# Reordered value products, spread fills and POOL transfers, a fifth expert-weight place and shorter norms in a two-layer gated cross-attention and MoE kernel

**Profile.** How to read it: one execution, slowest core, us unless ns; L and a number is a source line. 1 busy time by engine, 2 the same in 40 slices (tenths; PEclk the granted TensorE clock), 3 DMA queues, 4 the chain that set the end, 5 groups by cost and what they waited for, 6 DMA issues and landing times. The chain is left out here.

```text
span 1305.7 us, 25241 instructions
## 1 busy us (share of the span) xinstructions
PE 1099.6 (84%) x8548; PEld 659.4 (51%) x8548; DVE 784.0 (60%) x1887; ACT 618.0 (47%) x1331; POOL 391.5 (30%) x1038
## 2 busy tenths in 40 slices
PE   3699998899985777787899898979887887888998
PEld 1255444576542665454444444445555655655555
DVE  2578887435764115566787778697657655434343
ACT  1276664554653343455566655655443433532221
POOL 2343333422436013453333314332334322100000
PEclk9999997899987798788898998999989977979999
DMA  8544444563435342556554534524253533101000
GB/s 229 172 137 143 131 121 149 165 193 84 134 108 152 108 150 76 166 154 190 166 150 147 164 118 131 151 88 127 72 158 103 158 104 112 57 13 41 25 9 9
DMA packets 173240, 158.76 MB, mean 122 GB/s; under 512 B 12682, under 2 KB 147210, under 8 KB 173066
## 3 DMA queue, kind: packets, MB, share of 16 engines
q1 hardware_dynamic: 168920, 142.02, 36.5%
q0 software_dynamic: 4192, 15.12, 3.8%
HBM read 91.56 MB, written 67.63 MB: 122 GB/s over the span
## 5 line engine op out<-in xcount | busy, mean ns | idle before, releaser
L1055 ACT ACTIVATE prob<-e_ps 128x512 f32<-128x512 f32 (+1 forms) x768 | 399.4, 580 | 167.8 <-PE e_ps L1570 135.2
L1218 DVE TENSOR_REDUCE nmax<-s_ps 128x1 f32<-128x512 f32 x512 | 327.1, 682 | 124.2 <-PE s_ps L1535 123.6
L1570 PE MATMUL e_ps<-Qst,Kst 75*128 75x256 bf16 x1408 | 250.6, 290 | 13.9 <-DMA Qst<-mrow 9.7
L1535 PE MATMUL s_ps<-Kst,Qst 72*128 72x512 bf16 x512 | 195.0, 407 | 41.0 <-DVE nmax L1218 27.7
L1586 PE MATMUL av_ps<-prob,Vx 128*32 128x256 f32 (+1 forms) x3072 | 219.2, 407 | 0.0
L1570 PEld LDWEIGHTS e_ps<-Qst,Kst 75*128 75x128 bf16 x1408 | 128.9, 102 | 128.4 <-issue 59.0
L1586 PEld LDWEIGHTS av_ps<-prob,Vx 128*32 128x32 f32 x3072 | 85.0, 116 | 91.9 <-issue 51.6
L980 POOL TENSOR_TENSOR mparts<-nmax,zeros 128x8 bf16<-128x8 f32 x128 | 26.7, 209 | 348.2 <-issue 338.1
L1059 ACT ACTIVATE OT<-av_ps 128x256 f32<-128x256 f32 x128 | 49.1, 384 | 162.8 <-PE av_ps L1586 162.4
L1227 DVE TENSOR_REDUCE nmax<-s_ps 128x2 f32<-128x512 f32 x128 | 84.8, 685 | 64.6 <-PE s_ps L1549 62.0
L1223 DVE TENSOR_REDUCE nmax<-s_ps 128x2 f32<-128x512 f32 (+1 forms) x96 | 65.2, 685 | 57.6 <-PE s_ps L1545 57.4
(11 more groups left out here) (189 smaller groups left out, 1672.4 us busy)
## 6 DMA issues: line engine op xcount, KB each, us to landing
q_parts<-qp SPq DMA_DIRECT2D x96, 192.0 KB, 2.4
k_parts<-kp SPq DMA_DIRECT2D x48, 384.0 KB, 3.5
Qst<-q_parts SPq DMA_DIRECT2D x128, 144.0 KB
Kst<-k_parts SPq DMA_DIRECT2D x64, 288.0 KB
k_parts<-kp SPq DMA_DIRECT2D x48, 192.0 KB, 2.6
Kst<-k_parts SPq DMA_DIRECT2D x64, 144.0 KB
ctxT<-in_ctxT SPq DMA_DIRECT2D x16, 256.0 KB, 4.5
FB<-xs_rows SPq DMA_DIRECT2D x22, 128.0 KB, 2.3
```

Of the source, the lines that this page charges most:

```text
L1055: act.activation(prob[:, RING_AT[st] % RING, half * 512:half * 512 + w], e_ps[:, x % EBANKS, 0:w], ACT.Exp).then_inc(e_drained, 1)
L1218: ve.tensor_reduce(nmax[:, g, u, h % GH:h % GH + 1], s_ps[:, c % SBANKS, :], AX.X, ALU.max, negate=True).then_inc(s_drained, 1)
L1535: last = pe.matmul(s_ps[:, c % SBANKS, :], Qst[0:ROWS, par, s, u * P:u * P + P], Ks[0:ROWS, par, s, :], start=True, stop=True)
L1570: last = pe.matmul(o, Ks[0:KROWS, par, h, t * P:t * P + P], Qst[0:KROWS, par, h, :], start=True, stop=not a.rope)
```

**Timings so far.**

| | before |
|---|---|
| median of 3 runs (lowest to highest) | 1306.16 us (1304.36 to 1318.72) |
| profiled execution, its own time | 1307.47 us |
| span of its trace | 1305.7 us |
| granted TensorE clock, mean | 0.923 |
| TensorE matmul busy | 1099.6 us (84%) |
| VectorE busy | 784.0 us (60%) |
| ScalarE busy | 618.0 us (47%) |
| POOL busy | 391.5 us (30%) |
| DMA | 158.76 MB, mean 122 GB/s |

**Reference program.**

```python
x = x + tanh(g_xattn[0]) * L0_xattn(layernorm(x), ctx)       # att0: q from x, k and v from 512 context rows
x = x + tanh(g_ffn[0]) * L0_ffn(layernorm(x))                # m0: 8 experts, the best one of each row, H = 512, relu
def L1_xattn(hidden, ctx):
    x = ln(hidden + mha(hidden, hidden), ln1_g, ln1_b)       # att1: 256 keys
    x = ln(x + mha(x, ctx), ln2_g, ln2_b)                    # att2: 512 keys
    return ln(x + relu(x @ fc1 + b1) @ fc2 + b2, ln3_g, ln3_b)   # f
x = x + tanh(g_xattn[1]) * L1_xattn(layernorm(x), ctx)
def L1_ffn(x):
    x = x + attention(rmsnorm(x, g1), wq, wk, wv, wo)        # att3: rope, causal, 4 k/v heads
    return x + moe(rmsnorm(x, g2))                           # m1: 4 experts, softmax gate, the best two, H = 384, silu
x = x + tanh(g_ffn[1]) * L1_ffn(x)
```

**Patch.**

- WRING, the number of weight places, goes from 4 to 5; the normed rows `zg` that lay behind them move into `FB`, and `rt` moves into `m0_hid`.
- A value product is placed ahead of the last S unit of its slot and no longer behind it.
- The zero fill of `xs_rows`, two transfers of 11 tiles at the start, becomes 22 transfers of one tile each in the bodies 1 to 3; the load of `m0c` is moved into body 0.
- POOL's weight gathers and scatters stand at one position each, and the tiles begin at position 26 (before: 24).
- The gain and shift of the norms are folded into scalar_tensor_tensor, the affine norm's gain taken ahead of the reciprocal deviation; the projection and the norm of att3 are placed earlier, and so are two of its transposes of the maxima (ahead of the k projection), its v projection later.
- The choice of the expert is made in three steps.

```diff
 NT = HALF * SQ // TILE + E0 - 1
-WRING = 4
+WRING = 5
 WCOLS = 2 * H0 + H0 // P + D
...
         it[8] = [("aT", n, None)]
-        it[11] = [("proj", n, None)]
-        it[14] = [("apply", n, None)]
+        it[10 if a.rope else 11] = [("proj", n, None)]
+        it[12 if a.rope else 14] = [("apply", n, None)]
     else:
         it[8] = [("resid", n, None)]
-        it[12] = [("apply", n, None)]
+        it[10] = [("center", n, None)]
+        it[13] = [("apply", n, None)]
     return it
...
         put(n, 14, ("f.stat", i, 0))
-        put(n, 15, ("f.norm", i, None))
-        put(n + 1, 0, ("f.gain", i, None))
-        put(n + 1, 1, ("f.shift", i, None))
+        put(n, 15, ("f.center", i, None))
+        put(n + 1, 0, ("f.scale", i, None))
         put(n + 1, 2, ("f.gate", i, None))
...
         put(n + 1, 8, ("f.rms", i, None))
-        put(n + 1, 10, ("f.gain1", i, None))
         put(n + 1, 11, ("f.nT", i, None))
...
+    put(0, 5, ("m0.const", 0, None))
+    for k in range(2 * NT):
+        put(1, 4 + 2 * k, ("m0.fill", k // NT, k % NT))
     for b in range(B):
         if b % HALF < HALF - 1:
-            for p, kind in ((3, "m0.gate"), (6, "m0.choose"), (9, "m0.rank")):
-                put(b + 2, p, (kind, b, None))
+            put(b + 2, 3, ("m0.gate", b, None))
+            for k in range(3):
+                put(b + 2, 5 + k, ("m0.choose", b, k))
+            put(b + 2, 9, ("m0.rank", b, None))
     for g in range(B // HALF):
...
         n = last + 1
-        for p, kind in ((11, "m0.gate"), (12, "m0.choose"), (13, "m0.rank")):
-            put(n, p, (kind, last, None))
+        put(n, 11, ("m0.gate", last, None))
+        for k in range(3):
+            put(n, 12, ("m0.choose", last, k))
+        put(n, 13, ("m0.rank", last, None))
         for k in range(3):
             put(n, 14 + k, ("m0.plan", g, k))
+        for j in range(GT):
+            put(n, 16 + j, ("m0.scatter", g, j))
         for k in range(WRING):
-            put(n, 16 + k // 2, ("m0.wload", g, k))
-        for j in range(GT):
-            put(n, 17 + j // 2, ("m0.scatter", g, j))
+            put(n, min(17 + 2 * k, 20 + k), ("m0.wload", g, k))
         per, rate = tile_pace(g)
-        put(n, TILES_AT - 2, ("m0.xload", g, 0), ("m0.xload", g, 1))
+        put(n, TILES_AT - 1, ("m0.xload", g, 0), ("m0.xload", g, 1))
         for k in range(NT):
...
         put(n, p + 5, ("xT", m, None), ("xstore", m, None))
-        put(n, p + 6, ("q", m, None), ("qsplit", m, None), ("xstat", m + 1, None))
+        put(n, p + 5, ("xstat", m + 1, None))
+        put(n, p + 6, ("q", m, None), ("qsplit", m, None))
         put(n, p + 7, ("k", m, None), ("ksplit", m, 0))
...
 FFN_ITEMS = ffn_items()
-TILES_AT = 24
+TILES_AT = 26
 MOE0_ITEMS = moe0_items()
...
         for hf in range(QUARTERS):
-            put((3, 4, 7, 11)[hf] if opens_half(n + 1) else PARTS_AT[hf], ("loadqk", n + 1, hf))
+            put((4, 5, 7, 11)[hf] if opens_half(n + 1) else PARTS_AT[hf], ("loadqk", n + 1, hf))
     if n > lo:
         put(2, ("loadres", n - 1, None))
-    put(5, ("maxT", n, 2))
-    put(9, ("maxT", n, 3))
+    put(4 if a.rope else 5, ("maxT", n, 2))
+    put(8 if a.rope else 9, ("maxT", n, 3))
     if n + 1 < hi:
...
     if n + 1 < hi:
-        put(10, ("v", n + 1, None))
+        put(12 if a.rope else 10, ("v", n + 1, None))
     if n + 3 < hi:
...
         units = [s_units(*x) for x in ahead]
+        product = []
         if s >= a.gs:
-            units += [[("AV", n, (s // a.gs - 1, x))] for x in range(a.avs) if (x + 1) * a.gs // a.avs - 1 == s % a.gs]
+            product = [("AV", n, (s // a.gs - 1, x)) for x in range(a.avs) if (x + 1) * a.gs // a.avs - 1 == s % a.gs]
         elif n > lo:
             p = att(n - 1)
-            units += [[("AV", n - 1, (NG - 1, x))] for x in range(p.avs) if (x + 1) * a.gs // p.avs - 1 == s]
+            product = [("AV", n - 1, (NG - 1, x)) for x in range(p.avs) if (x + 1) * a.gs // p.avs - 1 == s]
+        if product:
+            units.insert(max(1, len(units) - 1), product)
         tiles = TILE_ITEMS.get((n, s), [])
...
-        wbig = sb("wbig", [P, max(3 * E1 * H1 + 2 * HF, WRING * WCOLS + GT * D)])
+        wbig = sb("wbig", [P, max(3 * E1 * H1 + 2 * HF, WRING * WCOLS)])
         w_0 = wbig[:, 0:WRING * WCOLS].rearrange("p (r c) -> p r c", r=WRING)
-        zg = wbig[:, WRING * WCOLS:WRING * WCOLS + GT * D].rearrange("p (t d) -> p t d", t=GT)
         w1_1 = wbig[:, 0:E1 * H1].rearrange("p (e h) -> p e h", e=E1)
...
         kp = sb("kp", [P, PARTS, SC], BF16)
-        rt = sb("rt", [P, 2, SQ])
         nmax = sb("nmax", [P, 4, QT, GH])
...
+        def zg(j, t):
+            return as_rows(FB[:, 2 + 3 * (j // BT), :])[:, j % BT:j % BT + t, :]
         xs_in = FB[:, 0, :].rearrange("p (a t d) -> p a t d", a=2, t=QT)
...
         m0_hid = sb("m0_hid", [P, 2, H0 // P * TILE])
+        rt = m0_hid[:, 0, 0:2 * SQ].rearrange("p (a c) -> p a c", a=2)
         ohb = sb("ohb", [P, QT, E0], BF16)
...
         blank_stored = sem("blank_stored")
+        m0c_loaded = sem("m0c_loaded")
         below_made = sem("below_made")
...
         VECS = 16
-        LATE = 16 * 8
+        LATE = 16 * 7
         W1 = 16 * (2 + 3 * E1)
...
                     att_step(kind, n, arg)
+                elif kind == "m0.const":
+                    sp.dma_start(m0c[:, :], dram["m0c"]).then_inc(m0c_loaded, 16)
+                elif kind == "m0.fill":
+                    sp.dma_start(xs_rows[n][arg * TILE:(arg + 1) * TILE, :], dram["blank"]).then_inc(blank_stored, 16)
                 elif kind == "m0.xload":
...
             late(iota[:, :], dram["iota"].partition_broadcast(P))
-            late(m0c[:, :], dram["m0c"])
             late(fc1b[:, :], dram["fc1b"])
             late(gw1[:, :], dram["gw1"])
-            for g in range(B // HALF):
-                blank = dram["blank"].unsqueeze(0).to_broadcast([NT, TILE, D])
-                sp.dma_start(xs_rows[g].rearrange("(n r) d -> n r d", r=TILE), blank).then_inc(blank_stored, 16)
             for st in STEPS[4:]:
...
                     po.wait_ge(m0_planned, 2 * n + 2)
-                    po.wait_ge(blank_stored, 16 * B // HALF)
+                    po.wait_ge(blank_stored, 16 * 2 * NT)
                     index = bass.IndirectOffsetOnAxis(ap=ypos[:, n, arg:arg + 1], axis=0)
-                    po.indirect_dma_start(out=xs_rows[n], out_offset=index, in_=zg[:, arg, :], in_offset=None) \
+                    po.indirect_dma_start(out=xs_rows[n], out_offset=index, in_=zg(arg, 1)[:, 0, :], in_offset=None) \
                         .then_inc(m0_sent, 16)
...
                 elif kind == "m0.gate" and n == 0:
-                    act.wait_ge(late_loaded, LATE)
+                    act.wait_ge(m0c_loaded, 16)
                     act.activation(below[:, :], below_f, ACT.Copy).then_inc(below_made, 1)
...
-            def apply_norm(L, dst, src, t, rms=False):
-                mv, rstd = L["mv"], L["rstd"]
+            def apply_norm(L, dst, src, t):
                 for i in range(t):
-                    if rms:
-                        last = ve.tensor_scalar(dst[:, i, :], src[:, i, :], rstd[:, i:i + 1], None, ALU.mult)
-                    else:
-                        last = ve.tensor_scalar(dst[:, i, :], src[:, i, :], mv[:, i, 0:1], rstd[:, i:i + 1],
-                                                ALU.subtract, ALU.mult)
+                    last = ve.tensor_scalar(dst[:, i, :], src[:, i, :], L["mv"][:, i, 0:1], L["rstd"][:, i:i + 1],
+                                            ALU.subtract, ALU.mult)
+                return last
+            def center_gain(L, dst, src, gain, t):
+                for i in range(t):
+                    ve.scalar_tensor_tensor(out=dst[:, i, :], in0=src[:, i, :], scalar=L["mv"][:, i, 0:1],
+                                            in1=vecs[:, VI[gain], :], op0=ALU.subtract, op1=ALU.mult)
+            def scale_shift(L, dst, src, shift, t):
+                for i in range(t):
+                    last = ve.scalar_tensor_tensor(out=dst[:, i, :], in0=src[:, i, :], scalar=L["rstd"][:, i:i + 1],
+                                                   in1=vecs[:, VI[shift], :], op0=ALU.mult, op1=ALU.add)
+                return last
+            def scale_rms(L, dst, src, gain, t):
+                for i in range(t):
+                    last = ve.scalar_tensor_tensor(out=dst[:, i, :], in0=src[:, i, :], scalar=L["rstd"][:, i:i + 1],
+                                                   in1=vecs[:, VI[gain], :], op0=ALU.mult, op1=ALU.mult)
                 return last
...
-            def one_hot(dst, src, e, tiles):
+            def one_hot(dst, src, e, tiles, part=None):
                 bc = [P, tiles, e]
...
                 eq, top, low = lg4[:, 0:tiles, 0:e], mx[:, 0:tiles], mn[:, 0:tiles]
-                ve.tensor_reduce(top, src, AX.X, ALU.max)
-                ve.drain()
```

(62 more changed lines are left out.)

**Predicted.** The prediction took TensorE to bound the kernel, 84% busy over 1305.7 us. Its terms summed to -50 us, of which about 70%, -36 us, was kept, giving 1270 us, range 1248 to 1294.

**After the run.** New time over old: 0.9691, so faster.

The changed kernel takes 1272.58 us (median of 4, 1262.13 to 1274.61) against 1310.6 us of the kernel before in the same comparison: 38.0 us less, ratio 0.9691 with a 95% interval of 0.9621 to 0.976. The profiled execution is the fastest of the four, 1262.13 us (span 1260.3 us).

What follows compares the result with a forecast made beforehand.

Steps and rivals of the forecast that it cites:

- That the change is worth the part of TensorE's waits that it takes away: Whole kernel: TensorE, busy for 84% of 1305.7 us, sets the end, so only its removed waits count, -50 us in sum.
- The start, 6 to 8 us: Kernel start: with the fills moved later, first operand stores queue only behind constants, shortening the 12.8 us Kst wait; 6 to 8 us.
- The normed rows, 14 us: Called the third attention: earlier projection and norm, one multiply fewer, remove nearly all the 20.8 us wait; about -14 us.
- The transposes ahead of the rope products, 5 us: At the rope products: a transpose placed ahead saves some of the 11.5 us wait; about -5 us.
- The norms change VectorE by little: On VectorE: the norms and the choice in three steps change it by little; no saving given.
- mparts and the weights, 9 and 5 us: Second set of tiles: spread POOL transfers cut the 19.6 us mparts wait, about -9; fifth weight place cuts wbig's, about -5.
- nmax, 10 us: At the 27.7 us wait for nmax: a value product placed before it saves about 10 us.
- The other side: Whole kernel: later tiles delay gather and reload some 8 us each, clock falls, VectorE's maxima starve; 1325 us, slower 0.03.
- Later tiles were to double the wait for the first S products: Following batch: tiles two positions later push its stores closer to its first S products; the 3.4 us wait may double.

**Why the forecast was right, and which of its terms were not.**

The kernel was forecast at 1270 us (1248 to 1294) and took 1272.6 us, 38.0 us less than before, where 36 us less were forecast.

**The main cause.** The 38 us are the sum of three parts; no single one is the cause. Each of them shortens a chain that TensorE waited for, and one of them, the value product, also makes the same matmuls keep TensorE busy for less time. By themselves, on the kernel before, they measured: fused norms and the new order of the fourth attention 0.9871 (0.9795 to 0.9946), the zero fill out of the start 0.99 (0.9825 to 0.9975), the value product ahead of the last S unit 0.9919 (0.9876 to 0.9963). That is 1.29, 1.00 and 0.81%, together 3.1%. With these three, and the choice in three steps, but without the tiles' part, the kernel measured 0.9713, with everything 0.9691. (No run takes a single one of the three out of the whole, and the choice in three steps was not measured by itself.) The idle time of TensorE adds up in the same way: 17.2, 7.9 and 8.7 us less in the three traces, 33.8 us, and 32.3 us less in the trace that has them together without the tiles' part. Busy time times granted clock, an estimate of the busy time at full clock, was 1014.9 us before, 1000.2 us with the value product alone and 1002.8 us after the whole change, and 1011.1 us or more in every kernel without the value product's part. The fourth part, the fifth weight place with spread POOL transfers and later tiles, measured 1.0006 (0.9966 to 1.0046).

**That the change is worth the part of TensorE's waits that it takes away: failed in part.** The sum was counted in waits only, 50 us of which 70%, 36 us, should stay. In the two traces the idle time fell by 21.8 us. The other 23.6 us of the 45.4 us are busy time of the same 8548 matmuls: some 11 us by a clock of 0.932 instead of 0.923, and some 13 us at equal clock, by the estimate above. Where the clock was 1.00 in both traces, from the first exponent drain on, 640 matmuls took 78.95 us of busy time before and 76.05 us after; with the value product alone 641 of them took 76.88 us. The forecast had no term for this, nor for the clock. The traces flatter the clock somewhat: the changed kernel's five runs on record show 0.922 to 0.932, 0.925 in the mean, against 0.920 in the kernel before. That the total came out within 3 us is therefore luck in part: waits that were to go and came back elsewhere were made good by a gain in busy time that wasn't counted.

**The start, 6 to 8 us: held.** The zero fill was to make room for the first operand stores. The wait for Kst fell from 12.8 to 5.8 us, and with the fill alone moved the first drain came 7.3 us earlier.

**The normed rows, 14 us: held as a wait, not as a term.** They were put down to the third attention; the rows are those of the fourth, which the code calls att3. Their wait fell from 20.8 to 2.5 us. But the new order of the fourth attention alone, with the norms' old instructions, gave a ratio of 0.9938, some 8 us, and TensorE's idle time over the span fell by only 1.8 us with it, by 4.8 us (40.0 to 35.2 us) in the fourth attention itself.

**The transposes ahead of the rope products, 5 us: failed.** The 11.5 us for the rope products became 12.8 us for Vx. The step that failed is that a transpose freed of one releaser runs free: the v projection was moved to position 12, just ahead of the transpose at 13, and all of these share the one PSUM bank `misc`. What a transpose waits for is the drain of whatever stands before it in that bank; the order only chose another one.

**The norms change VectorE by little: failed as a reason to count nothing.** VectorE's busy time indeed fell by only 6.7 us. But with the fused norms the idle time of TensorE was 188.9 us, against 204.3 us with the order alone. About half of this lies in the third attention, where only the norms differ: 30.2 us idle with the order alone, 22.2 us with the fused norms, and the wait for nmax there fell from 16.3 to 11.7 us. The multiplies that left are short, in the fourth attention for example. Groups of the kernel before (line, instruction, busy us, mean ns):

```profile
L1171 DVE TENSOR_SCALAR tmp<-newres,la_rstd 128x128 f32<-128x128 f32 x16 | 3.9, 286 | 2.9 <-POOL la_rstd L953 2.5
L1315 DVE TENSOR_TENSOR normed<-tmp,vecs 128x256 f32<-128x256 f32 x8 | 3.4, 425 | 0.6
```

and after:

```profile
L1204 DVE SCALAR_TENSOR_TENSOR normed<-newres,la_rstd,vecs 128x128 f32<-128x128 f32 x16 | 4.9, 348 | 4.3 <-POOL la_rstd L967 3.9
```

Two times 286 ns and once 425 ns, 997 ns and a drain between them, became two times 348 ns, 696 ns, between a reciprocal deviation from POOL and a transpose for which TensorE waits. That wait itself was 2.2 us with the order alone and 2.3 us with the fused norms, so the gain didn't come through it. Fewer steps of VectorE between two maxima fit the shorter wait for nmax, but no run isolates them, and how much of the 17 us belongs to the norms is not settled.

**mparts and the weights, 9 and 5 us: failed.** This is the largest miss. The weights' wait did go (10.6 us before, 0.7 us after), but the whole wait for mparts fell by 2.3 us only (its longest from 9.2 to 6.1 us), and other waits took the place of both: this part alone, on the kernel before, measured a ratio of 1.0006. Spreading doesn't make POOL's transfers shorter. The second set of tiles in the changed kernel, from the timelines of POOL, of the DMA queue and of TensorE:

```profile
412.65 0.98 POOL L1020 DMA_INDIRECT wbig<-in_w,widx  x1 [0.30 <-issue]
413.93 0.98 POOL L1026 DMA_INDIRECT xs_rows<-FB,ypos  x1 [0.30 <-issue]
415.22 0.96 POOL L1026 DMA_INDIRECT xs_rows<-FB,ypos  x1 [0.30 <-issue]
416.49 0.98 POOL L1020 DMA_INDIRECT wbig<-in_w,widx  x1 [0.30 <-issue]
...
420.27 0.87 SPq L775 DMA_DIRECT2D FB<-xs_rows  x2
...
426.19 0.66 PE L1551 MATMUL misc<-ident,FB 128*128 128x128 f32 x2 [10.28 <-DMA FB<-xs_rows]
```

and in the kernel before:

```profile
418.96 0.97 POOL L1012 DMA_INDIRECT xs_rows<-wbig,ypos  x1 [0.30 <-issue]
...
421.20 0.88 SPq L757 DMA_DIRECT2D FB<-xs_rows  x2
...
423.41 0.66 PE L1521 MATMUL misc<-ident,FB 128*128 128x128 f32 x2 [1.37 <-DMA FB<-xs_rows]
```

Each transfer takes 1.0 us of POOL and 0.3 us to the next, 13 of them now and 12 before. The last scatter is issued earlier than before, at 415.22 us and not at 418.96 us, and yet the rows reach TensorE later: from the last scatter to the issue of the load it is 5.1 us (2.2 us before), from there to the transpose 5.9 us (2.2 us before). Weight gathers are issued among and behind the last scatters now, and ahead of all of them before; that they hold up the rows' transfers fits this, but isn't shown. In the first set, where before there was 1.5 us of waiting for mparts, there are now 7.1 us. And the wait for nmax is 23.9 us with the tiles' part and 20.1 us without it. The Trainium skill, in "DMA: Bandwidth & Descriptors", section "SWDGE vs HWDGE vs iDMA", says that for a transfer issued from GpSimd a core of that engine computes the descriptors in software; this trace agrees, with POOL busy for 0.96 to 0.98 us in each of the transfers above.

**nmax, 10 us: held in time, not whole in its mechanism.** The value product alone measured a ratio of 0.9919, about 11 us, and took 8.7 us from the wait for nmax, as forecast; but it also shortened the busy time at equal clock, as said above. In the whole change the wait for nmax is 3.8 us less only, because the tiles' part raises it: without that part it is 7.6 us less.

**The other side.** Later tiles were to double the wait for the first S products behind the second half; it went from 3.4 to 2.1 us. The clock didn't fall in the whole change. With the value product alone it was 0.915 in the mean of ten runs against 0.920 before, less than the ten differ among themselves (0.905 to 0.926). VectorE's maxima weren't starved: with the value product alone TensorE waited for them less.

**What to carry to other kernels.**

Count a removed wait only after naming what releases the engine next; where steps share one buffer, moving one step ahead of a slow drain puts another one behind it. Large transfers that nobody needs soon don't belong in the queue ahead of the first operands. Where TensorE sets the end, compare its idle time, its busy time and its granted clock before a gain is put down to waits: if busy time times clock falls for the same matmuls, their order matters as well. And measure each part by itself, since one that adds nothing (here a fifth weight place and spread transfers) hides behind the others.

**What the runs showed of the hardware.**

The time of the same matmuls depends on what stands next to them, at the same granted clock. In the kernel before, one S product, a transpose of the maxima, another S product and a value product took 1.86 us until the next exponent product (from 124.06 to 125.92 us); with the value product ahead of the last S product the same four took 1.66 us (121.62 to 123.28 us), at a clock of 1.00 in both.

The last mixture of experts is untouched by the change but for the steps at its beginning. It took 153.0 us before and with the value product, the fill or the tiles alone, 148.5 us with the order of the fourth attention alone, 147.9 us with the norms' part and 147.8 us after the whole change. The difference goes with the granted clock: 0.96 or 0.97 in the first four, 0.98 or 0.99 in the last three. In the kernel before, a stretch at half speed (1.2 GHz of 2.4) falls into it. The first line has the stretch, its length, PE busy, granted clock, DMA share and GB/s; the second is TensorE's longest wait in it:

```profile
1140.70:1157.80 17.10, 13.59 (x89) 0.51 0.08 25
1152.49 0.66 PE L1521 MATMUL misc<-ident,normed 128*128 128x128 f32 x2 [3.18 <-DVE normed L1315]
```

With the norms' part the like stretch had a clock of 0.82:

```profile
1125.00:1142.00 17.00, 14.54 (x105) 9.28 (x106) 7.57 (x35) 7.00 (x15) 1.29 (x4) 0.82 0.08 25
```

The wait doesn't explain how the slow stretch began: it ended at 1152.49 us, and TensorE sat idle for no more than 0.8 us at a time in the 10 us before 1140.7 us. What brought the clock down there isn't shown. Nor does less idle time alone raise it: the value product's trace has 8.7 us less of it and the lower clock.

The clock rows need care at the start of a trace. In the kernel before they give 1.00 from 0 us on, but four exponent products of the same shape took 1.06 us at first and 0.61 us later:

```profile
64.46 1.06 PE L1570 MATMUL e_ps<-Qst,Kst 75*128 75x256 bf16 x4
...
67.43 0.61 PE L1570 MATMUL e_ps<-Qst,Kst 75*128 75x256 bf16 x4
```

The Trainium skill, in "TensorE: Matmul & The Clock Gate", part 1, says that the throttled state is the default and that activity releases the throttle; the matmuls of this trace agree, slower until 65 us than behind it, while the clock rows don't show it.

A scalar_tensor_tensor over 128x128 float32 took 348 ns, about as much as a tensor_scalar with two per-row operands (343 to 373 ns on the rows of the attentions), so there the multiply that was folded in came free; a tensor_scalar with one per-row operand took 286 ns.
